# Three recurrence steps for each stage of a shared expert, with the table of units in four parts and new places for loads, rows and the final wait

**Profile.** How to read it: one execution, slowest core, us unless ns; L and a number is a source line. 1 busy time by engine, 2 the same in 40 slices (tenths; PEclk the granted TensorE clock), 3 DMA queues, 4 the chain that set the end, 5 groups by cost and what they waited for, 6 DMA issues and landing times. The chain is left out here.

```text
span 978.8 us, 28297 instructions
## 1 busy us (share of the span) xinstructions
PE 848.5 (87%) x10512; PEld 640.4 (65%) x10513; DVE 623.3 (64%) x1370; ACT 502.6 (51%) x985; POOL 216.0 (22%) x179
## 2 busy tenths in 40 slices
PE   4888898895999777699679997989798999999991
PEld 4778888885444222244368885767566888888881
DVE  5556776787643899799856645444743565655651
ACT  4555666565543999588635534545553233332330
POOL 1000000000000000000000000666474465656554
PEclk9999999999999899999799997999999999999997
DMA  6831101111000000000025841243367577768753
GB/s 170 168 74 22 21 16 21 23 24 29 1 0 1 0 1 0 0 1 0 0 46 158 166 101 44 91 129 125 108 188 168 78 108 99 103 89 111 104 77 44
DMA packets 122062, 66.31 MB, mean 68 GB/s; under 512 B 90865, under 2 KB 115844, under 8 KB 121990
## 3 DMA queue, kind: packets, MB, share of 16 engines
q1 hardware_dynamic: 106094, 42.01, 21.5%
q0 software_dynamic: 15856, 23.27, 12.9%
q10 hardware_dynamic: 40, 0.01, 0.0%
HBM read 19.20 MB, written 28.27 MB: 48 GB/s over the span
## 5 line engine op out<-in xcount | busy, mean ns | idle before, releaser
L536 POOL DMA_INDIRECT out<-tmp,wt_l x78 | 123.5, 1583 | 100.5 <-issue 63.6
L1177 ACT ACTIVATE tmp<-ps,b_t 128x256 f32<-128x256 f32 x156 | 65.5, 471 | 145.2 <-PE ps L892 145.2
L665 PE MATMUL ps<-xh,wt_h 128*128 (+1 forms) x288 | 112.0, 389 | 30.0 <-DVE maxes L1397 22.5
L591 PE MATMUL ps<-big 128*128 128x64 f16 x3072 | 102.5, 193 | 19.0 <-DVE big L1286 15.3
L490 POOL MEMSET wt_l<- 128x532 f16 x1 | 0.5, 541 | 528.3 <-PE ps L691 528.3
L591 PEld LDWEIGHTS ps<-big 128*128 128x128 f16 x3072 | 95.6, 98 | 28.5 <-DVE big L1286 24.5
L892 PE MATMUL ps<-big 128*128 128x256 f16 x936 | 108.8, 273 | 4.0 <-issue 3.1
L665 PE MATMUL ps<-xh,wt_l 128*128 (+1 forms) x288 | 111.7, 388 | 0.0
L665 PE MATMUL ps<-xl,wt_h 128*128 (+1 forms) x288 | 111.5, 387 | 0.0
L1397 DVE TENSOR_REDUCE maxes<-big x72 | 87.7, 1220 | 35.5 <-ACT big L1037 28.7
L909 PE MATMUL ps<-big 128*128 x936 | 108.4, 273 | 0.0
(11 more groups left out here) (236 smaller groups left out, 1616.5 us busy)
## 6 DMA issues: line engine op xcount, KB each, us to landing
tmp<-in_L_ffn_rw SPq DMA_DIRECT2D x16, 512.0 KB, 4.3
out<-xn SPq DMA_DIRECT2D x16, 256.0 KB
rows<-wt_l POOLq DMA_DIRECT2D x1, 1862.0 KB, 9.8
xn<-in_x SPq DMA_DIRECT2D x2, 768.0 KB, 9.0
out<-tmp,wt_l POOLq DMA_INDIRECT x78
big<-in_L_cond_Wx SPq DMA_DIRECT2D x1, 1024.0 KB, 5.8
big<-in_L_cond_Wh SPq DMA_DIRECT2D x1, 1024.0 KB, 8.1
xn<-in_x SPq DMA_DIRECT2D x2, 512.0 KB, 6.6
```

Of the source, the lines that this page charges most:

```text
L536: pool.indirect_dma_start(out[:, :], bass.IndirectOffsetOnAxis(dst_i[:, at:at + 1], 0), yr[u][:, h * D:(h + 1) * D], None, bounds_check=T ...
L591: mm = pe.matmul(gate_ps(par, s)[:, u * N:(u + 1) * N], w[:, cols], hb[:, u, low, k * N:(k + 1) * N], start=False, stop=low == 1, skip_gro ...
L665: mm = pe.matmul(o, w[:, piece, k * P:(k + 1) * P], r[x][:, k, :, :], start=n == 0, stop=n == 5)
L1177: ins = act.activation(hfr[u % 2][:, ht * UROWS:(ht + 1) * UROWS], ps[:, 2 * (u % 2) + b, (ht % 2) * UROWS:(ht % 2 + 1) * UROWS], ACT.Gelu ...
```

**Timings so far.**

| what | before |
|---|---|
| time, median of 3 (range) | 978.38 us (976.96 to 979.93) |
| profiled execution: time / span | 980.56 / 978.8 us |
| TensorE busy, whole span | 848.5 us (87%) |
| VectorE / ScalarE / GpSimd busy | 623.3 / 502.6 / 216.0 us |
| first up product of the stages | 594.5 us |
| first product of the unit loop | 751.0 us |
| last indirect write issued | 969.0 us |
| TensorE's granted clock, 596 to 606 us | 0.50 |
| TensorE's granted clock, 606 to 612 us | 0.99 to 1.00 |

**Task.**

```python
# second layer: N=64 sequences, T=64 steps, D=256, H=512, E=8 experts, TOP_K=2
def step(prev_h, xw_t):                      # xw = x @ Wx + b
    next_h = jnp.tanh(prev_h @ Wh + xw_t)
    return next_h, next_h
flat = hs.reshape(T_all, D)                  # 4096 tokens
probs = softmax(flat @ router_w + router_b)
topk_probs, topk_idx = top_k(probs, 2)
shared = gelu(flat @ sw1 + sb1) @ sw2 + sb2
h1 = gelu(einsum('td,edh->teh', flat, rw1) + rb1)
expert_out = einsum('teh,ehd->ted', h1, rw2) + rb2
out = x + shared + einsum('ted,te->td', expert_out, weights)
```

**Change tried.** Stages do three recurrence steps instead of two, with the down product cut in halves between the second and the third; the batches are routed at stages 0, 3, 6 and 11 instead of 0, 4, 9 and 16, and the second half of a batch's rows has stages of its own (`SECOND_AT`). TensorE starts the stages when all but three of the first layer's pairs are summed, and ScalarE and VectorE no longer wait for the last transposes ahead of the stages. The index tile `row_j` is doubled, and the rows' tails are written by half batch. The table of units is made in four parts, in stages 13 to 16; for dummy units its third row is 0 instead of the number of real units. Loads and stores of SyncE are reordered, and SyncE instead of GpSimd waits for the last results.

```diff
-BATCH_AT = (0, 4, 9, 16)
+BATCH_AT = (0, 3, 6, 11)
+SECOND_AT = (2, 5, 9, 15)
+TABLE_AT = (13, 14, 15, 16)
-FILL_AT = (13, 15, 19, 21, 23, 25, 27)
+FILL_AT = (5, 8, 10, 14, 15, 16, 17)
-        row_j = sb("row_j", [P, BT, TOP_K], U32)
+        row_j = sb("row_j", [P, 2, BT, TOP_K], U32)
-        hf = [tmp[:, 2048 + 512 * i:2560 + 512 * i] for i in range(2)]
+        hf = [tmp[:, 512 * i:512 + 512 * i] for i in range(2)]
...
@@ sync: loads and stores @@
-                if n == RNN_FROM - 1:
-                    sp.wait_ge(x2_new, 1)
-                    load_part(0)
-                    load_part(1)
-                if n >= RNN_FROM and n - RNN_FROM + 2 < EARLY_PARTS:
-                    load_part(n - RNN_FROM + 2)
+                if n >= RNN_FROM - 1 and n - RNN_FROM + 1 < EARLY_PARTS:
+                    load_part(n - RNN_FROM + 1)
...
                 load_part(i)
-                if i - EARLY_PARTS < 4:
-                    store_base(i - EARLY_PARTS)
-            for s in range(4, 6):
+            for s in range(4):
                 store_base(s)
...
                 if i == RING - 1:
-                    for s in range(6, SUPERS):
+                    for s in range(4, SUPERS):
                         store_base(s)
...
+            for u in range(RING):
+                sp.wait_ge(u_out[u], OUT0 + 16 * HALVES * (TURNS if u < LAST else TURNS - 1))
@@ gpsimd @@
-            pool.wait_ge(down, 8)
+            pool.wait_ge(down, PAIRS)
...
-                pool.wait_ge(row_tail, 2 * b + 2)
+                pool.wait_ge(row_tail, 2 * s + 2)
...
-            for u in range(RING):
-                pool.wait_ge(u_out[u], OUT0 + 16 * HALVES * (TURNS if u < LAST else TURNS - 1))
@@ tensor @@
-            pe.wait_ge(x2_new, PAIRS)
+            pe.wait_ge(x2_new, PAIRS - 3)
             pe.wait_ge(b1_ready, 1)
             pe.wait_ge(e_lo, PARTS.index((E, 1)) + 1)
             for m in range(STAGES + LAG):
-                t = EARLY + 2 * m
+                t = EARLY + 3 * m
+                if m == 1:
+                    pe.wait_ge(x2_new, PAIRS)
                 if m < STAGES:
                     hidden_up(m)
                 if t < T:
                     rnn_step(t)
...
                 if m >= LAG:
-                    hidden_down(m - LAG)
+                    hidden_down(m - LAG, 0)
                 if t + 1 < T:
                     rnn_step(t + 1)
-                if m - 2 in BATCH_AT:
-                    weight_turn(BATCH_AT.index(m - 2))
+                if m >= LAG:
+                    hidden_down(m - LAG, 1)
+                if t + 2 < T:
+                    rnn_step(t + 2)
+                if m in SECOND_AT:
+                    weight_turn(SECOND_AT.index(m))
@@ scalar @@
-                if n > 4:
+                if n == RNN_FROM:
                     x2_high(n - 1)
                 for slot in range(RNN_SLOTS):
                     if n >= RNN_FROM:
                         rnn_tanh((n - RNN_FROM) * RNN_SLOTS + slot)
+                    if slot == 0 and n > RNN_FROM:
+                        x2_high(n - 1)
...
-            for n in range(4):
-                act.wait_ge(d_x2[n], 32 * 4)
...
-                if t + 1 < T:
-                    rnn_tanh(t + 1)
+                for step in (t + 1, t + 2):
+                    if step < T:
+                        rnn_tanh(step)
@@ vector @@
-                    if slot == 0 and n > 4:
+                    if slot == (1 if n > RNN_FROM else 0) and n > 4:
                         x2_low(n - 1)
...
-                if b:
-                    dve.wait_ge(d_rows[2 * b - 2], 128)
-                    dve.wait_ge(d_rows[2 * b - 1], 128)
-                dve.tensor_copy(row_j[:, :, :], place_2).then_inc(row_idx, 1)
-                dve.tensor_copy(rows32[:, :, W_AT:W_AT + SLOTS], w9[:, :, :]).then_inc(row_tail, 1)
...
+                if b >= 2:
+                    dve.wait_ge(d_rows[2 * b - 4], 128)
+                    dve.wait_ge(d_rows[2 * b - 3], 128)
+                dve.tensor_copy(row_j[:, b % 2, :, :], place_2).then_inc(row_idx, 1)
+                tails(2 * b)
+            def tails(s):
+                if s >= 2:
+                    dve.wait_ge(d_rows[s - 2], 128)
+                own = slice(4 * (s % 2), 4 * (s % 2) + 4)
+                dve.tensor_copy(rows32[:, own, W_AT:W_AT + SLOTS], w9[:, own, :]).then_inc(row_tail, 1)
...
-                row(dve.tensor_copy(unit_i[:, 2, :], unit_f[:, 1, :]))
+                row(dve.scalar_tensor_tensor(out=unit_i[:, 2, :], in0=unit_f[:, 0, :], scalar=float(E), in1=unit_f[:, 1, :],
+                                             op0=ALU.is_lt, op1=ALU.mult))
...
-            for n in range(4):
-                dve.wait_ge(d_x2[n], 32 * 4)
...
-                if m - 1 == BATCH_AT[-1]:
-                    unit_table()
+                if m in SECOND_AT:
+                    tails(2 * SECOND_AT.index(m) + 1)
+                if m == TABLE_AT[0]:
+                    table_fills()
+                if m == TABLE_AT[1]:
+                    table_ends()
+                if m == TABLE_AT[2]:
+                    table_experts()
+                if m == TABLE_AT[3]:
+                    table_units()
```

More of the change, by code:

```diff
@@ L308, in turns_before @@
         def turns_before(m):
-            return sum(2 * (m > at + 1) + 3 * (m > at + 2) for at in BATCH_AT)
+            return sum(2 * (m > at + 1) for at in BATCH_AT) + sum(3 * (m > at) for at in SECOND_AT)
         def up_use(m):
@@ L314, in row_use @@
         def row_use(s, b):
-            m = BATCH_AT[s // 2] + 1 + s % 2
+            m = SECOND_AT[s // 2] if s % 2 else BATCH_AT[s // 2] + 1
             return min(m + 1, STAGES) + turns_before(m) + b
@@ L508, in superchunk_rows @@
                     for j in range(TOP_K):
-                        to_rows(rows[:, tt, :].bitcast(I16), row_j[:, tt, j:j + 1], d_rows[s])
+                        to_rows(rows[:, tt, :].bitcast(I16), row_j[:, b % 2, tt, j:j + 1], d_rows[s])
                     if tt == first + 2 and between is not None:
@@ L774, in hidden_up, with hidden_down @@
                 mm.then_inc(up1, 1)
-            def hidden_down(m):
+            def hidden_down(m, half):
                 c, ht = m // 4, m % 4
[L779 to L782, removed]
+                if half == 0:
+                    pe.wait_ge(split_lo, 2 + m + 1)
+                    if ht == 0:
+                        pe.wait_ge(added, 2 * c + 1)
+                for tt in (2 * half, 2 * half + 1):
                     for hp, wp in ((0, 0), (0, 1), (1, 0)):
@@ L790, in hidden_down @@
                     pe.wait_ge(bank_free, weight_use(c // 2) + 1)
-                    for b in range(2):
+                    for b in (half,):
                         for tt in (2 * b, 2 * b + 1):
@@ L861, in _ @@
                     row_turn(2 * b, 1)
-                if m - 2 in BATCH_AT:
-                    b = BATCH_AT.index(m - 2)
+                if m in SECOND_AT:
+                    b = SECOND_AT.index(m)
                     row_turn(2 * b + 1, 0)
@@ L1151, in _ @@
                     rows_out(2 * BATCH_AT.index(m - 1), 0)
-                if m - 2 in BATCH_AT:
-                    rows_out(2 * BATCH_AT.index(m - 2) + 1, 0)
-                if t + 1 < T:
-                    rnn_tanh(t + 1)
+                if m in SECOND_AT:
+                    rows_out(2 * SECOND_AT.index(m) + 1, 0)
+                for step in (t + 1, t + 2):
+                    if step < T:
+                        rnn_tanh(step)
                 if m in BATCH_AT:
@@ L1159, in _ @@
                     rows_out(2 * BATCH_AT.index(m - 1), 1)
-                if m - 2 in BATCH_AT:
-                    rows_out(2 * BATCH_AT.index(m - 2) + 1, 1)
-                    weights_out(BATCH_AT.index(m - 2))
+                if m in SECOND_AT:
+                    rows_out(2 * SECOND_AT.index(m) + 1, 1)
+                    weights_out(SECOND_AT.index(m))
                 if m in FILL_AT:
@@ L1577, in places @@
                 link(dve.tensor_reduce(place_2, place_j[:, :, :, :], AX.X, ALU.add))
-                if b:
-                    dve.wait_ge(d_rows[2 * b - 2], 128)
-                    dve.wait_ge(d_rows[2 * b - 1], 128)
-                dve.tensor_copy(row_j[:, :, :], place_2).then_inc(row_idx, 1)
-                dve.tensor_copy(rows32[:, :, W_AT:W_AT + SLOTS], w9[:, :, :]).then_inc(row_tail, 1)
-                dve.tensor_copy(rows32[:, :, DST_AT:DST_AT + 1],
-                                consts[:, K_DST + BT * b:K_DST + BT * (b + 1)].unsqueeze(2)).then_inc(row_tail, 1)
+                if b >= 2:
[8 more added lines that the diff above has]
+                dve.tensor_copy(rows32[:, own, W_AT:W_AT + SLOTS], w9[:, own, :]).then_inc(row_tail, 1)
+                dve.tensor_copy(rows32[:, own, DST_AT:DST_AT + 1],
+                                consts[:, K_DST + 4 * s:K_DST + 4 * s + 4].unsqueeze(2)).then_inc(row_tail, 1)
             def hidden(m):
```

(26 more changed lines are left out.)

**Forecast.** TensorE was taken to bound the kernel where the change acts. Savings where it stands still, together 19.5 us, less about 1.5 us and 1 to 2 us of losses, left 17 us: 961.5 us, between 954 and 969.

**Effect.** Run time went down by 1.2%.

The changed kernel takes 966.86 us (median of 4, 965.39 to 969.23), the kernel before 978.94 us beside it: a ratio of 0.9881, 95% interval 0.9855 to 0.9908, or 12.1 us less. The profiled execution of after is the shortest of its four (965.39 us), that of before (980.56 us) is longer than all four of its timed runs (976.96 to 979.93 us), so the two traces lie 15.3 us apart; a part of what they show is spread between runs.

A forecast was written before the change was run, and what follows sets the result against it.

The forecast's parts named there:

- TensorE bounds, so the third step is worth little: In the 35 stages: TensorE has little idle time and the same products, so three steps instead of two gain little.
- The start of the stages, 5.5 us: TensorE's waits of 2.8 and 3.6 us at the stages' start: some 4.5 us saved, plus about 1 us half clock.
- The end, 3 us: At the end, dummy units wait 3.55 us for results they don't touch; about 3 us of it go.
- The table of units, 7 us: One-piece table on VectorE holds TensorE 4.0 us and slows products behind; four parts should save all 7 us.
- Row writes and closer stages: Second batch's places: doubled index tile saves about 4 us; against it about 1.5 us in stages 0 to 2, 1 to 2 us at row writes.
- The half clock in the 4 us: Behind 2.4 us of idle at the second batch's places, an up product takes 2.59 us where 1.3 is usual.

**Why the prediction was right, and where it was not.**

The forecast was 961.5 us, 17 us less, between 954 and 969 us. Measured were 966.9 us, 12.1 us less, and inside the range. The main cause of the gain is not the third step. Three things around it make the time: the waits ahead of the stages that were dropped (5.7 us, by putting them back), the copies of each pair behind the recurrence's first tanh instead of ahead of it (3.4 us by the times, 4.9 us in the trace's stretch), and the end of the program (4.8 us in the trace). Each was measured by itself; together they are 13.9 us, if they add up. All the rest of the change, the three steps, the rows, the loads and the table among it, then comes to -1.8 us, which is nothing within the spread of the runs. It is a sum of parts that cancel, as the points show.

Point by point:

- **TensorE bounds, so the third step is worth little.** Right. With two steps for each stage, and the other changes kept, the kernel took 961.5 us, 5.4 us less than with three as the change has it, and 1.2 us less than with three and the last loads spread (962.7 us). The two variants lie within each other's spread; neither shows a gain from the third step.
- **The start of the stages, 5.5 us.** Right in size: with the waits put back the kernel took 972.6 us, 5.7 us more, and TensorE waited 9.0 us instead of 4.3 us between 585 and 620 us, where 4.5 us less had been forecast. Two in-order queues explain it: TensorE's first up product stood behind a sum that its operands don't need, and ScalarE's first gelu and tanh behind transposes of other tokens. The Trainium skill, "PSUM — Partial Sum Buffer", section "Engine vs sequencer instructions", states that the queues of ScalarE, VectorE and GpSimd are strictly first in, first out. The trace agrees: the tanh of step 33 came 7.2 us behind the last pair's copy, with a wait of 4.69 us for transposes between them, and comes 2.5 us behind it without that wait.
- **The end, 3 us.** Too small: 4.8 us in the trace. The dummy units' wait gave 3.55 - 0.30 = 3.25 us, as read. Left out was the move of the final waits to SyncE: from the last write's issue to the end it was 9.8 us in the one trace with GpSimd waiting and is 8.2 to 8.4 us in the seven with SyncE. No run made this move without the change for the dummy units, so that the move is the cause of these 1.6 us is likely and not shown.
- **The table of units, 7 us.** This step failed in size. It was read as the wait of 4.0 us that the table caused in the kernel before, plus 3 us of half clock behind it. Put back in one piece into the changed kernel with spread loads, the table cost 3.3 us (966.0 against 962.7 us), with a wait of 2.4 us. In the kernel before VectorE spent 5.9 us on the table (697.99 to 703.88 us) right ahead of the low part and the sum that TensorE waited for, and as much in the run with the table put back; only the wait behind it was shorter in the new schedule. What the table costs in the old schedule was not run by itself.
- **Loads.** This step was missing. The change casts the last four parts of the expert weights in stages 14 to 17, and a stage without recurrence steps lasts about 2.6 us there, while the last of these loads took 4.44 us on the chain. So ScalarE waited 2.4 us for a load with a gelu behind it, VectorE's low parts came late with it, and TensorE stood still for 2.1 us and then ran at half clock for a while (0.83 over 690 to 700 us). With these casts at stages 14, 17, 20 and 23 the kernel took 962.7 us, 4.1 us less. It took back what the table in parts gave. The forecast gave the moved casts no cost.
- **The order of the pairs' copies.** Missing too, and worth 3.4 us of gain. The change sets ScalarE's copy of a finished pair (two tiles of the first layer's result) behind the first tanh of the next pair, and VectorE's low part one slot later. Before, ScalarE idled for 1.96 us for a sum with a tanh standing behind it, and the three steps of a pair lay 2.47, 2.55 and 2.27 us apart; in the changed kernel all lie 2.27 us apart. With the old order put back they lay 2.47, 2.54 and 2.27 us apart again, the stages began at 592.0 us instead of 587.2, and the kernel took 970.2 us. The prediction looked for waits of TensorE alone; some 0.5 us for each of ten pairs is too little to show among its longest.
- **Row writes and closer stages.** Not measured alone: 4 us were to be gained by the doubled index tile, 1.5 us lost in the first stages without a down product, 1 to 2 us lost where closer batches wait for row writes. What the other parts leave for these is about -1 us (12.1 - 5.7 - 3.4 - 4.8 - 3.3 + 4.1), not clear of the spread. VectorE's wait of 5.65 us for row writes ahead of the second batch's index tile is gone. In the changed kernel TensorE still waits 2.9 us for the recurrence's high and low parts between 598 and 735 us: 1.5 us in a first stage, as forecast, and 0.8 us later, both behind a batch's routing on VectorE, and only 0.6 us behind a row write. With two steps for each stage these waits are gone. The half clock in the 4 us (1.3 us) stood in the trace of the kernel before behind a wait of 2.4 us, and not in the trace of that kernel with the end alone changed, where the wait was 1.6 us.

So that the time lay in the range is in part luck: two missing terms, +3.4 to 4.9 us and -4.1 us, nearly cancelled. Of the remaining difference the table's shortfall of some 4 us is the largest part; the end's 1.8 us more and about 2 us less from rows and closer stages cancel too. The forecast's terms add up to 16 to 17 us, of which it took the upper end.

**What to carry to other kernels.**

When work is packed into fewer or shorter stages, compare each transfer's time with the new stage, also for engines that had idle time: a cast in every stage, each behind a load of 4.44 us, stalled stages of 2.6 us. In an in-order queue an instruction that waits for late data belongs behind those whose data is ready; here moving one copy behind one tanh, and dropping waits for data of other tokens, gave more than the new schedule. And when a change has many parts, put them back one at a time: the part in its title was worth nothing.

**What the runs showed of the hardware.**

- The clock's fall is no fixed price of a wait. At the first tanh of the stages TensorE waited 2.58 us in the changed kernel and in the one with the last loads spread, two programs that differ only from stage 15 on. Over 590 to 595, 595 to 600 and 600 to 605 us its granted clock was then 0.91, 0.75 and 1.00 in the one and 0.87, 0.50 and 0.95 in the other: about 3.4 and 6.8 us at half clock, worked out from these shares. The Trainium skill, "TensorE: Matmul & The Clock Gate", section "Part 1: The HAM clock gate", calls the number of slow matmuls at a kernel's start "run-variable"; these two traces show the like behind a wait inside a kernel.
- ScalarE's table load took 1.28 us, and gelu began 0.01 us behind it (590.77 + 1.28 = 592.05, gelu at 592.06), with 0.02 us between the copy ahead and the load. The Trainium skill, "ScalarE: Activation LUTs", section "What ACT_TABLE_LOAD costs", states about 1283 ns, as measured, and a drain of about 1380 ns with it; on ScalarE's rows here no such gap stands beside the load, and the measurement decides.
